# Marking pairs of tiles ahead of tanh in a graph layer kernel

**Trace summary.** The page is one execution under the profiler, slowest core; times in us unless marked ns, Lnnn a source line. Parts: engine busy times, 40 slices in busy tenths (PEclk is TensorE's granted clock), DMA queues, the critical chain, the costliest instruction groups (busy, mean ns, idle before and its releaser), DMA issues.

```text
span 937.3 us, 6402 instructions
## 1 busy us (share of the span) xinstructions
PE 916.8 (98%) x2499; PEld 447.1 (48%) x2499; DVE 841.9 (90%) x443; ACT 813.9 (87%) x318; POOL 188.0 (20%) x92
## 2 busy tenths in 40 slices
PE   7899999999999999999999999999999999999995
PEld 4454444444444444444444444444444444566663
DVE  4799999999999999989999899989999899997953
ACT  4798979989898998979899798997989799897961
POOL 0000000073001900037000650008200090002802
PEclk9999999999999999999999999999999999999998
DMA  8999988879877898878988789887988779887400
GB/s 340 418 426 405 355 315 299 322 282 327 322 299 278 313 347 300 322 276 310 346 296 311 283 319 331 313 293 281 341 310 320 293 279 353 309 302 287 150 23 25
DMA packets 38881, 281.73 MB, mean 301 GB/s; under 512 B 2752, under 2 KB 19648, under 8 KB 22720
## 3 DMA queue, kind: packets, MB, share of 16 engines
q1 hardware_dynamic: 30192, 276.77, 79.3%
q10 hardware_dynamic: 8656, 4.52, 1.7%
HBM read 277.09 MB, written 4.19 MB: 300 GB/s over the span
## 4 chain that ended last, share of the span: by engine, by line
PE 95%; DMA 2%; SPq 1%; ACT 1%; DVE 1%; POOL 1%; issue 0%; DVEq 0%; POOLq 0%
PE accT L705 81%; PE accT L714 9%; PE last_acc L714 3%; DMA ring<-adj_tiles 2%; PE turned L743 1%; PE accT L680 0%; SPq L254 0%; ACT ring L369 0%; ACT ring L366 0%; PE turned L680 0%; SPq L251 0%; DVE ring L472 0%; POOL rstd L227 0%; PE counts L736 0%; PE turned L761 0%
## 5 line engine op out<-in xcount | busy, mean ns | idle before, releaser
L705 PE MATMUL accT<-ring,hid 128*128 128x512 f32 x1792 | 775.7, 594 | 4.3 <-ACT ring L369 4.3
L705 PEld LDWEIGHTS accT<-ring,hid 128*128 128x128 f32 x1792 | 340.1, 191 | 425.1 <-issue 424.3
L369 ACT ACTIVATE ring<-ring 128x4096 f32<-128x4096 f32 x126 | 452.1, 3615 | 4.3 <-DVE ring L460 1.6
L366 ACT ACTIVATE ring<-ring 128x4096 f32<-128x4096 f32 x88 | 317.8, 3611 | 81.8 <-DVE ring L472 78.5
L489 DVE SCALAR_TENSOR_TENSOR pair_mark<-ring 128x4096 bf16<-128x4096 f32 x56 | 247.6, 4421 | 39.2 <-issue 29.2
L472 DVE TENSOR_SCALAR ring<-ring 128x4096 f32<-128x4096 f32 x88 | 198.5, 2284 | 9.5 <-DMA ring<-adj_tiles 9.5
L460 DVE SCALAR_TENSOR_TENSOR ring<-ring 128x4096 f32<-128x4096 f32 (+1 forms) x46 | 176.9, 3862 | 2.1 <-DMA ring<-adj_tiles 2.0
L241 POOL TENSOR_TENSOR neg_mean<-moments,pool_const 128x8 f32<-128x8 f32 x7 | 15.1, 2155 | 700.6 <-DVE moments L527 700.6
L494 DVE TENSOR_TENSOR marks<-marks,pair_mark 128x4096 bf16<-128x4096 bf16 x56 | 128.4, 2292 | 1.9
L714 PE MATMUL accT<-ring,hid 128*128 128x512 f32 (+1 forms) x256 | 93.0, 487 | 0.0
L714 PEld LDWEIGHTS accT<-ring,hid 128*128 128x128 f32 x256 | 48.2, 190 | 34.2 <-issue 31.1
(11 more groups left out here) (54 smaller groups left out, 202.5 us busy)
## 6 DMA issues: line engine op xcount, KB each, us to landing
ring<-adj_tiles SPq DMA_DIRECT2D x126, 2048.0 KB, 7.8
ring<-adj_tiles SPq DMA_DIRECT2D x8, 512.0 KB, 8.5
x_sb<-x SPq DMA_DIRECT2D x8, 512.0 KB, 9.0
hid<-xT_tiles SPq DMA_DIRECT2D x15, 256.0 KB, 19.2
out<-norm_sb ACTq DMA_DIRECT2D x7, 512.0 KB, 8.8
hid<-xT_tiles ACTq DMA_DIRECT2D x1, 256.0 KB, 3.1
out<-norm_sb ACTq DMA_DIRECT2D x1, 256.0 KB, 3.4
out<-norm_sb ACTq DMA_DIRECT2D x1, 128.0 KB, 1.9
```

The source lines that it names most:

```text
L366: nc.scalar.activation(ring[:, t % R, :, :], ring[:, t % R, :, :], ACT.Square).then_inc(act_squared, 1)
L369: nc.scalar.activation(ring[:, t % R, :, :], ring[:, t % R, :, :], ACT.Tanh).then_inc(filtered, 1)
L705: last = nc.tensor.matmul(accT[:, parity, a, :], hid[:, t, c * D:(c + 1) * D], ring[:, t % R, c, a * BANK:(a + 1) * BANK], start=(t == 0 a ...
```

**Timings so far.**

- median of 3 runs: 939.53 us (939.47 to 940.66)
- the profiled execution: 939.17 us, span 937.3 us
- busy: TensorE, VectorE, ScalarE: 916.8, 841.9, 813.9 us (98%, 90%, 87%)
- chain that ended last: PE 95%, DMA 2%, all others 1% or less
- marks of a pair (L489), adds of marks (L494): 4.42 us x64, 2.29 us x56
- square on VectorE (L460), clip (L472), whole tile: 4.42 us, 2.28 us
- ScalarE square (L366), tanh (L369): 3.61 us x88, 3.62 us x126
- load of a tile, from issue to landing: 7.8 us
- granted clock of TensorE, mean; 34 to 40 us: 0.992; 0.72

**Computes.**

```
x: (8192, 128), adj: (8192, 8192) float32
sim  = tanh(adj * adj)
filt = sim * (adj > 0)
keep per row the 350 largest of filt (all of them when fewer are nonzero) -> new_adj
h2   = tanh(x @ W_proj + b_proj)
feat = relu(new_adj @ (h2 @ W_gcn) + b_gcn)
out  = layernorm(x + feat)
```

**Patch.** From block 1 on VectorE waits for its own squares or clips (`squared`), not for tanh (`filtered`), before it marks a pair, and it marks right behind the odd tile of the pair, not two tiles later. ScalarE waits until the pair of a tile is marked (`paired`) before it squares or takes tanh. The last pair of block 0 is marked and folded in block 1 right ahead of the first pair of block 1; later blocks fold at their own end. Loads into slots last used in block 1 or later no longer wait for the marks.

```diff
--- before.py
+++ after.py
@@ -259,7 +259,8 @@
                 if freed:
 
                     sp.wait_ge(bank_product, BANKS * (T - R + 1))
-                    sp.wait_ge(paired, T - R + 1)
+                    if T - R < NT:
+                        sp.wait_ge(paired, T - R + 1)
                 sp.dma_start(ring[:, s, :, :], adj_tiles[b, t]).then_inc(tile_loaded[s], 16)
 
             def load_x(source, groups):
@@ -361,7 +362,11 @@
                         done.then_inc(filtered, 1)
 
             def tanh_tile(b, t):
-                act.wait_ge(squared, b * NT + t + 1)
+                if b == 0:
+                    act.wait_ge(squared, t + 1)
+                else:
+
+                    act.wait_ge(paired, b * NT + t // 2 * 2 + 2)
                 if t in ACT_SQUARES:
                     nc.scalar.activation(ring[:, t % R, :, :], ring[:, t % R, :, :],
                                          ACT.Square).then_inc(act_squared, 1)
@@ -479,7 +484,10 @@
                 n = b * PAIRS_OF_TILES + t // 2
                 tiles = ring[:, s - 1:s + 1, :, :].rearrange("p s (h c) i -> p s h (c i)", h=2)
                 target = marks if t == 1 else pair_mark
-                dve.wait_ge(filtered, b * NT + t + 1)
+                if b == 0:
+                    dve.wait_ge(filtered, t + 1)
+                else:
+                    dve.wait_ge(squared, b * NT + t + 1)
                 if t == 1 and b > 0:
                     dve.wait_ge(block_folded, 2 * b)
                 elif t > 3:
@@ -540,12 +548,14 @@
                     if first and t >= HIDDEN_LAG:
                         for q in HIDDEN_AFTER[t - HIDDEN_LAG]:
                             add_hidden_bias(q)
-                    counting = t - FOLD_LAG
+                    counting = t - FOLD_LAG if first else t
                     if counting > 0 and counting % 2:
+                        if b == 1 and t == 1:
+                            count_pair(0, NT - 1)
+                            fold_marks(0)
                         count_pair(b, counting)
-                    elif counting == -1 and not first:
-                        count_pair(b - 1, NT - 1)
-                        fold_marks(b - 1)
+                        if not first and t == NT - 1:
+                            fold_marks(b)
                     if not first and t == AT_ADD:
                         add_and_measure(b - 1, GROUPS, b)
 
@@ -554,8 +564,6 @@
             for b in range(NIB):
                 block_steps(b, b % 2)
             last_b = NIB - 1
-            count_pair(last_b, NT - 1)
-            fold_marks(last_b)
 
 
             dve.wait_ge(counted, NIB)
```

**Estimate beforehand.** The prediction took TensorE to bound the kernel: 939.5 us before, plus a 6.4 us stall and 1.7 us slow restart, made 947.6, and a little for small stalls 948.0 us, range 945.5 to 952.5.

**Outcome.** The edit cost 0.82% of the run time.

The changed kernel took 947.4 us, median of four runs (946.49 to 948.27), against 939.5 us before: ratio 1.0082, 95% interval 1.0064 to 1.0099, so about 7.9 us slower. The profiled execution of the changed kernel took 946.49 us, span 944.7 us, 7.4 us more than the span before. Such a difference of spans is one pair of executions; the medians are the result.

The account below looks back on a forecast made before the run.

Parts of the forecast that it names:

- TensorE bounds the kernel, and only a new wait of it can move the time: Whole kernel: TensorE holds 95% of the chain that ended last and is never idle from 60 to 900 us.
- The first tile of block 1 would be ready at 147.0 us, wanted at 140.6, a wait of 6.4 us: Boundary of blocks 0 and 1: new pair marked at 143.4, tanh adds 3.6, so TensorE stalls 6.4 us.
- A restart after a wait costs 1.7 us: Behind the stall: TensorE starts slowly, as nine matmuls took 5.72 us instead of 4.03 after 4.28 us idle.
- The second pair just fits behind the stall, by at least 1 us: Block 1, next pair: marked near 152.3, tanh done at 159.5, wanted by the stalled TensorE past 160.7.
- Settled blocks have slack, 2 to 4 us at the tightest place: Settled blocks: no stall expected; the end of a block is tightest and keeps about 2 to 4 us.
- Small further stalls, 0.4 us: No place given: a little for small stalls, taking the sum from 947.6 to 948.0 us.
- The way to the other side, that the ring's lead absorbs 6.4 us: First boundary: ScalarE's need is later or TensorE's records mislead; time stays 939.5 us; chance of within 0.2% 0.06.

**Why the prediction was right, and where its terms were off.**

The main cause of the loss of 7.9 us is one wait of TensorE, at the boundary where the new order of the marks sets in. There VectorE does the last pair of the old order (mark 4.42, add 2.29, folds 1.22 and 0.69 us) and the first mark of the new one (4.42 us) in a row, with ScalarE idle behind it, and TensorE waits 6.58 us for the first tile of block 1. With the mark and add of that last pair cut to 16 of 2048 columns the kernel took 939.35 us against 939.2 before, and with one more mark of 4.42 us in that place it took 951.75 us.

- *TensorE bounds the kernel, and only a new wait of it can move the time.* This held: the blocks behind the wait are 111.94 us apart before and after, nothing is given back, and everything that moved is in one wait and its restart.
- *The first tile of block 1 would be ready at 147.0 us, wanted at 140.6, a wait of 6.4 us.* Measured 6.58. Both times came earlier by about 1.2 us, as TensorE and VectorE both ended block 0 earlier in that execution; their distance is what counts, and it was read to 0.2 us.
- *A restart after a wait costs 1.7 us.* Measured 2.0 us here, and 1.8 us when the new order set in a block later. The figure came from a single wait near the start of the program, and that it came so near is in part luck: in three of the eight traces the wait at that early place was shorter (2.9 to 3.2 us, not 4.2 to 4.3) and cost nothing behind it. With the wait filled by matmuls nobody uses, the granted clock stayed at 1.00 and the same stretch was 1.89 us shorter, so it is the clock: in the changed kernel it fell from 1.00 to 0.50 in the wait, which is 2.4 to 1.2 GHz, and rose again behind it. The Trainium skill, "TensorE: Matmul & The Clock Gate", Part 1 (The HAM clock gate), gives these two levels for a busy and an idle array. The traces agree: stretches wholly inside either state read 1.00 or 0.50.
- *The second pair just fits behind the stall, by at least 1 us.* It fitted with more room: tanh of its first tile ended at 158.4, and TensorE, which had restarted slowly, wanted it near 161.8. Its second tile had 3.0 us. The room exists only because of the wait in front. When ScalarE took tanh of the first pair of block 1 without waiting for its mark, as in the kernel before, the kernel still took 947.36 us, and TensorE waited 5.33 us for the second pair instead. The prediction told the stall as a matter of the first pair; it belongs to VectorE's whole backlog, and the first pair that has to wait for its mark shows it.
- *Settled blocks have slack, 2 to 4 us at the tightest place.* There was no stall, so the sum was not touched, but the slack was under-read. In block 2 the last tile is the tightest: ScalarE took tanh of it and of the first two tiles of block 3 from 356.46 on, the last tile of block 2 was ready at 360.1, and TensorE wanted it at 365.0, 4.9 us later. The first tile of block 3 had 8.2 us. Six further marks of 4.42 us, one at the start of each of blocks 2 to 7, left the time at 947.28 us, and VectorE's wait for the projection took them up (40.3 us down to 14.3).
- *Small further stalls, 0.4 us.* There were none. The forecast was 948.0 us and the time 947.4, but this nearness is in part luck too. The wait and the restart as measured come to 8.6 us, against 7.9 between the medians. The start of the program alone moves the end of block 0 between 139.4 and 141.3 us in the eight traces, and medians of four executions each do not settle 0.7 us.
- *The way to the other side, that the ring's lead absorbs 6.4 us.* It does not at that boundary. One block later about half is absorbed: with blocks 0 and 1 both in the old order and the new one from block 2 on, the wait was 3.01 us and the kernel took 943.37 us, because in the kernel before VectorE had folded the old block 5.2 us ahead of TensorE's need there (247.4 against 252.6), and only 1.7 us ahead at the first boundary (138.94 against 140.6). The difference, 3.5 us, is about the difference of the two waits.

The traces show this much of why the lead is thin at the first boundary. VectorE works from 88 to 154 us without a gap of over 0.1 us in the kernel before; in block 0 it also adds the hidden biases. In the changed kernel the chain that ended last, followed back from TensorE's wait, runs through VectorE and ScalarE alone, to 77.7 us. That the biases are the reason for the thin lead is read from this order and was not tried.

**What to carry to other kernels.**

When the order of an engine is changed from some step on, price the step where old and new order meet: the late work of the old order and the early work of the new one stand in the queue together, once. Compare the end of that queue with the lead of the engine that bounds the kernel at that very step, and not with its average slack; here the same operations cost 7.9 us at one boundary, 4.3 at the next, and 26 us of further work in the settled blocks cost nothing. If taking one wait out of the new order does not bring the time back, look where the stall went before dropping the theory.

**What the runs showed of the hardware.**

How much a restart of TensorE costs did not follow from the wait before it. Where the new order sets in, waits of 3.01, 5.33, 6.58, 6.59 and 10.69 us were followed by losses of 1.8, 2.2, 2.0, 1.7 and 1.5 us, worked out as the stretch less its time at full speed. The 6.58 and 6.59 us are the same wait in two executions, of the changed kernel and of the one with six marks more in later blocks, and both run the same instructions up to there. The Trainium skill, "TensorE: Matmul & The Clock Gate", Part 1, calls the number of slow matmuls variable from run to run of one kernel. These two traces agree with that (2.0 and 1.7 us).

All eight traces have a wait near 35 us, with the same work in front of it. In five it took 4.24 to 4.30 us, and sixteen records behind it took 8.6 to 8.8 us. In three it took 2.93, 2.99 and 3.22 us, and the sixteen took 7.1 us, as at full speed. Two of the three, of the changed kernel and of the one with six marks more:

```profile
35.03 7.11 PE L713 MATMUL accT<-ring,hid 128*128 128x512 f32 x16 [2.93 <-ACT ring L374]
```

```profile
35.16 7.10 PE L721 MATMUL accT<-ring,hid 128*128 128x512 f32 x16 [3.22 <-ACT ring L374]
```

So a wait of 3.22 us cost nothing behind it, and the shorter one of 3.01 us, with the new order from block 2 on, cost 1.8 us. In that run TensorE began again at 256.35, and the clock was still at 1.00 over a microsecond later. It fell while TensorE was working, as these rows show (start and end us, length, busy time and records of PE, PEld, DVE, ACT, POOL, then granted clock, DMA share, GB/s):

```profile
257.00:257.50 0.50, 0.50 (x3) 0.26 (x2) 0.41 (x2) 0.50 (x1) 0.00 (x0) 1.00 0.92 393
257.50:258.00 0.50, 0.50 (x2) 0.14 (x2) 0.50 (x1) 0.50 (x1) 0.00 (x0) 0.60 0.99 426
258.00:261.00 3.00, 3.00 (x5) 1.22 (x4) 3.00 (x1) 1.81 (x1) 0.00 (x0) 0.50 0.69 295
261.00:262.00 1.00, 1.00 (x3) 0.38 (x2) 0.97 (x2) 0.40 (x1) 0.00 (x0) 0.99 0.00 0
```
